# Rows of three register tables padded to multiples of 16 words, in a two-layer graph network

**Trace summary.** How to read it: one execution, slowest core, us unless ns; L and a number is a source line. 1 busy time by engine, 2 the same in 40 slices (tenths; PEclk the granted TensorE clock), 3 DMA queues, 4 the chain that set the end, 5 groups by cost and what they waited for, 6 DMA issues and landing times. The chain is left out here.

```text
span 4425.2 us, 71751 instructions
## 1 busy us (share of the span) xinstructions
PE 2423.8 (55%) x17659; PEld 2066.2 (47%) x17659; DVE 3022.5 (68%) x8484; ACT 1907.9 (43%) x5540; POOL 3277.5 (74%) x3337
## 2 busy tenths in 40 slices
PE   6655555555555555444456655555555655555553
PEld 4444444444444444433335554555455554555552
DVE  8767667667667667655365777777777777777777
ACT  5343643643653553644554333333333333333334
POOL 4777777777777777777756777777777777777776
PEclk9656666666666666756567778777878778788776
DMA  4332332332332332333444444444444444444443
GB/s 123 92 99 76 103 99 76 104 99 76 104 96 76 105 97 76 104 97 93 98 122 137 133 132 130 132 133 130 132 132 132 131 132 132 132 130 132 133 130 89
DMA packets 258615, 495.79 MB, mean 112 GB/s; under 512 B 73683, under 2 KB 168395, under 8 KB 258220
## 3 DMA queue, kind: packets, MB, share of 16 engines
q0 software_dynamic: 153968, 371.50, 30.5%
q1 hardware_dynamic: 102544, 117.41, 9.4%
q10 hardware_dynamic: 1708, 2.30, 0.2%
HBM read 471.43 MB, written 59.32 MB: 120 GB/s over the span
## 5 line engine op out<-in xcount | busy, mean ns | idle before, releaser
L541 POOL DMA_INDIRECT got<-hk_table,dst x1563 | 1629.0, 1042 | 510.6 <-issue 464.3
L1577 POOL DMA_INDIRECT kv<-kv_table,dst_i x1611 | 1527.8, 948 | 500.5 <-issue 490.9
L1059 PE MATMUL bank<-got,oh 128*128 x2187 | 592.5, 281 | 956.7 <-issue 381.9
L1715 PE MATMUL bank<-qs,ohT 128*128 x3222 | 643.8, 351 | 861.6 <-DVE prod L1597 826.2
L800 DVE TENSOR_TENSOR acc<-acc,bank 128x129 f32 x2187 | 634.9, 290 | 660.0 <-PE bank L1061 221.4
L1715 PEld LDWEIGHTS bank<-qs,ohT 128*128 128x128 f32 x3222 | 537.7, 248 | 969.9 <-issue 701.4
L1059 PEld LDWEIGHTS bank<-got,oh 128*128 128x128 bf16 x2187 | 279.5, 128 | 1074.8 <-issue 873.1
L1163 ACT ACTIVATE away<-iota,negx 128x128 bf16<-128x128 f32 x2187 | 707.3, 386 | 0.0
L1683 ACT ACTIVATE wv_s<-att 128x24 f32<-128x24 f32 x537 | 119.6, 223 | 1267.7 <-DVE wv_s L1618 1209.2
L1169 ACT ACTIVATE oh<-away 128x384 bf16<-128x384 bf16 x733 | 383.2, 523 | 588.4 <-PE bank L1061 547.2
L1725 PE MATMUL bank<-wv_s,oh_f 128*128 128x136 f32 x3222 | 624.6, 345 | 7.2 <-DVE wv_s L1618 7.1
(11 more groups left out here) (240 smaller groups left out, 2954.7 us busy)
## 6 DMA issues: line engine op xcount, KB each, us to landing
lane_r<-lane_of_slot SPq DMA_DIRECT2D x269, 192.0 KB, 3.3
slots_by_bin<-sorted_chunk SPq DMA_DIRECT2D x637, 61.0 KB
kv<-kv_table,dst_i POOLq DMA_INDIRECT x1611, 2.8
got<-hk_table,dst POOLq DMA_INDIRECT x1563
kv_table<-new_kv SPq DMA_DIRECT2D x12, 512.0 KB, 2.9
hk_table<-hk POOLq DMA_DIRECT2D x6, 772.0 KB, 5.3
own_part<-oh SPq DMA_DIRECT2D x24, 128.0 KB, 1.8
out<-o SPq DMA_DIRECT2D x12, 256.0 KB
```

Of the source, the lines that this page charges most:

```text
L541: g.indirect_dma_start(out=got[:, (tile0[k] + t) % RING0, :], out_offset=None, in_=hk_d, in_offset=bass.IndirectOffsetOnAxis(dst0[:, k % 2 ...
L1059: t.matmul(o, w, low, start=True, stop=False)
L1577: g.indirect_dma_start(out=kv[:, r, i, :], out_offset=None, in_=kv_d, in_offset=bass.IndirectOffsetOnAxis(dst_i[:, t:t + 1], 0))\
L1715: ins = t.matmul(bank[1 + u % 3][:, i * D:(i + 1) * D], ohT[:, u % 4, i * P:(i + 1) * P], rows[i], start=True, stop=True)
```

**Old kernel.**

| what | value |
|---|---|
| time, median of 3 runs | 4431.17 us (4420.56 to 4431.25) |
| profiled execution, its time | 4426.95 us |
| profiled execution, its span | 4425.2 us |
| GpSimd busy | 3277.5 us (74%) |
| VectorE busy | 3022.5 us (68%) |
| TensorE busy (matmul) | 2423.8 us (55%) |
| ScalarE busy | 1907.9 us (43%) |
| gathers of layer 0 (L541) | 1563, 1042 ns each in the mean |
| adds of layer 0 (L800) | 2187, 290 ns each |
| SyncE's loads from run_row (L388) | 130, from 0.26 to 2.66 us, median 2.47 us |

**Task.**

```python
h = jnp.maximum(_layernorm(x, axis=-1), 0.0)
row = jnp.concatenate([edge_index[0], self_idx])
col = jnp.concatenate([edge_index[1], self_idx])
msg = x[col] * ew[:, None]
sums = jax.ops.segment_sum(msg, row, num_segments=n)
reduced = sums / jnp.maximum(cnt, 1.0)[:, None]
h = jnp.concatenate([reduced, x], axis=1) @ kernel + bias     # layer 0, x = x + relu(h)
...
q, k, v = ...                                                # layer 1, per edge
exp_att = jnp.exp(jnp.clip(att, -10.0, 10.0))
weighted_v = (att_norm[..., None] * v).reshape(-1, D_MODEL)
out = jax.ops.segment_sum(weighted_v, rows, num_segments=num_nodes)
```

**Modification.** The row of `slot_row` and `bin0_row` goes from 173 to 176 words, that of `run_row` from 49 to 64, so that every row begins at a multiple of 16 words (64 bytes) from the start of its table. The tables are read and written through views of the old size. In bytes, the second row of `slot_row` and `bin0_row` began at 692 and begins at 704; the rows of `run_row` began at 0, 196, 392 and 588 and begin at 0, 256, 512 and 768. The number, size and order of all instructions stay.

```diff
-        slot_row = sbp(phase, "slot_row", [1, 2, INC], I32)
-        bin0_row = sbp(phase, "bin0_row", [1, 2, INC], I32)
+        slot_rows = sbp(phase, "slot_row", [1, 2, -(-INC // 16) * 16], I32)
+        bin0_rows = sbp(phase, "bin0_row", [1, 2, -(-INC // 16) * 16], I32)
+        slot_row, bin0_row = slot_rows[:, :, 0:INC], bin0_rows[:, :, 0:INC]
...
-        run_row = sbp(phase, "run_row", [1, 2, 2, BINS], I32)
+        run_rows = sbp(phase, "run_row", [1, 2, 2, -(-BINS // 16) * 16], I32)
+        run_row = run_rows[:, :, :, 0:BINS]
```

**Outcome.** New time over old: 0.9951, so close to no change.

| | before | changed |
|---|---|---|
| median | 4425.28 us (4418.36 to 4431.25, 5 runs) | 4403.91 us (4401.38 to 4405.15, 5 runs) |
| profiled execution, its time | 4426.95 us | 4405.15 us |
| span | 4425.2 us | 4403.4 us |
| VectorE's last register load of layer 0 | 2268.1 us | 2245.9 us |

The ratio is 0.9951 with a 95% interval of 0.9936 to 0.9966: 21.4 us or about 0.5% faster; in us, the interval is 15 to 28. VectorE's last register load of layer 0 comes 22.2 us earlier and the end 21.8 us earlier, so the whole gain is made in layer 0.

What follows compares the result with a forecast made beforehand. The prediction took GpSimd's gathers to pace layer 0's chunks, with layer 1 unchanged: 4431 - 20 = 4411 us, or 4407 from the profiled 4427, so 4409 us, with 4396 to 4423 us for 8 times in 10.

Steps and rivals of the forecast that it cites:

- The loads become quick: Layer 0, odd chunks: 24-word loads of VectorE (5.38 us) and TensorE (5.68 us) fall to about 1.6 us.
- Most of the stalls are not on the path: Layer 0: of 158 us VectorE and 171 us TensorE stalls, nearly all become waits for gathers; 20 us reaches the end.
- The odd chunk read by itself: Layer 0: groups of 173.8 us against 159.1 us would promise six times 14.7, 88 us; the prediction did not adopt this.
- The size: Layer 0, chunks 1 to 10: GpSimd's 30.3 us in 33 waits for TensorE, less 10 us usual gaps, gives 20 us.
- two figures for the kernel before: Whole kernel: 4431 us less 20 gives 4411, the profiled 4427 us would give 4407; 4409 us was said.
- GpSimd is the pace: Layer 0: GpSimd gathers nearly without pause, 1.34 and 1.37 us each, and paces the chunks; with quick loads it never waits.
- The fear: Layer 0: 16-bit work lengthens 50 more gathers by 0.8 us, giving 4450 us; slower by over 0.3% had chance 0.04.
- SyncE's loads: Layer 0: SyncE's loads of run starts get shorter, but off the path; no gain was counted.

**Why the prediction was right.**

The prediction was 4409 us with a range of 4396 to 4423 us; the measured median is 4403.91 us, 21.4 us below the kernel before. The cause, in one sentence: with quick register loads everywhere TensorE keeps up, so that GpSimd, which paces layer 0 with 1563 gathers one behind the other, no longer has to wait for TensorE to free ring slots, and its idle time before the gathers fell from 510.6 to 489.6 us.

- **The loads become quick.** Loads of 24 words from rows at byte 692 were expected to fall from 5.4 and 5.7 us to 1.6 us. The longest loads fell from 5.53 us on VectorE and 5.70 us on TensorE to 1.85 and 1.81 us, with medians of 1.602 and 1.617 us. With the storage enlarged but the rows begun at the old bytes, the time was unchanged (ratio 0.9995, 0.9986 to 1.0004).
- **Most of the stalls are not on the path.** About 158 us of stalls on VectorE and 171 us on TensorE were taken away and 21 us arrived. TensorE's waits for gathers, between 324 and 1990 us, rose from 74.9 to 169.2 us, by 94 us. The prediction had nearly all of the removed stalls turn into such waits; 94 us of them are shown, and how far the two engines' stalls had overlapped wasn't measured. With each of the two tables padded alone the kernel took 20.7 and 16.4 us less, 37 us together against 21.4 us for both.
- **The odd chunk read by itself would have misled.** In the kernel before an odd chunk lasted 173.8 us and the even one before it 159.1 us, which promised six times 14.7 us, 88 us. After the change both take 163 to 165 us: the even chunks had been making up for the odd ones, and stopped when there was nothing left to make up. With slow loads in all 13 chunks the kernel took 124 us more than the changed one, not 13/6 of 21 us.
- **The size.** From GpSimd's 30.3 us of waits for TensorE in chunks 1 to 10, less the 0.3 us that precede any gather, a gain of 20 us was predicted. In the same stretch 12.5 us in 41 waits are left, which is 0.3 us each, so 20 us went. The prediction also took the point between two figures for the kernel before, 4431 and 4427 us; the five runs of the comparison had 4425 us, and this, not the saving, makes most of the 5 us between 4409 and 4404. The interval of the measured saving is 15 to 28 us, so that 20 and 21.4 us lie so close is in part luck; the waits in the trace are the firmer evidence.
- **GpSimd is the pace.** With GpSimd made slower by 0.15 us for each gather, the changed kernel took 229 us more, and the padding gained nothing any more: 4632.69 us with it and 4627.52 us without, with overlapping intervals. With four of the 64 slots of lead taken away, the kernel before lost 40 us and the changed one about 4 us, which is within the noise.
- **What might have made it slower did not come.** The fear was that VectorE's 16-bit work would fall on more gathers and lengthen them. The gathers' mean is 1042 ns before and after. In the trace before, 335 gathers overlap one of three 16-bit operations of VectorE (L583, L669, L683) and take 1.37 us in the mean, and the other 1228 take 0.95 us; after the change it is 333 and 1230, with the same means. So the fear had a ground, but the number of such gathers didn't grow.
- **SyncE's loads** got shorter, from a median of 2.47 to 0.75 us, and with only SyncE's table padded the time stayed (ratio 0.9993, 0.9984 to 1.0002), as predicted: they are off the path.

**What to carry to other kernels.**

Look at the register loads in the trace, which no busy time shows: start every row of a table from which an engine loads several registers on a multiple of 16 bytes, above all where a second buffer begins at an odd number of words. Before pricing such a stall, find the engine that never waits, and read what the change is worth from that engine's own idle time, not from the length of the stage in which the stall stands. Where stages differ, a ring can lend a slow one time that the next pays back, so the cost need not grow in step with the number of slow stages or with the lead: here six slow chunks of 13 cost 21 us and all 13 cost 124 us, and four slots fewer cost 40 us on top of the slow loads.

**What the runs showed of the hardware.**

- A load of 24 words took 1.60 us on VectorE from a row at a multiple of 16 bytes (704, 720) and 5.37 us from one at byte 4, 692 or 708; on TensorE 1.62 and 5.67 us. That is 67 ns for a word against 224 on VectorE and 236 on TensorE. The Trainium skill's page "Runtime: NRT & Kernel Launch", section "Instruction fetch mechanics", gives about 200 ns for a register even in bulk, for loads from HBM. These loads are from SBUF; the 224 and 236 ns are near that figure, the 67 ns are a third of it, and the page does not speak of the address.
- The durations fit loads of four words at a time from a multiple of 16 bytes and of single words otherwise: in the quick case 24 words took 1.60 us (six fours at 0.27 us), 12 words 0.75 us (three fours at 0.25 us), 2 words 0.54 us. SyncE's 12 words from byte 392, a multiple of 8 but not of 16, took 2.47 us, about 0.21 us a word, as from 196 and 588. This is inferred from durations alone; no run changed the number of words of a load by itself.
- The gap of 0.30 us behind each gather on GpSimd took in a small instruction at no cost: a memset of 0.09 us in front of each of 1563 gathers left the time unchanged (ratio 1.0004, 0.9995 to 1.0013), and one of 0.30 us added only 0.15 us for each.
- A gather of GpSimd took 1.37 us in the mean when one of VectorE's 16-bit operations of L583, L669 or L683 ran beside it (335 gathers of the kernel before) and 0.95 us otherwise (1228). Not every operation does this: beside the fp32 adds of L800 alone, 632 gathers took 0.948 us in the mean.
